# Both attention cores re-staged: wider score banks in the first, value products in halves of eight in the second, and two waits taken out of the stages before them

## The chip, the cores and the metric

The kernel runs on one core of one Trainium2 chip. The metric is the device time of one execution in microseconds (us). TensorE (PE) multiplies matrices into PSUM, VectorE (DVE) and ScalarE (ACT) work on what stands in PSUM and in SBUF, GpSimd (POOL) does small work and gathers, and SyncE (SP) issues the transfers between DRAM and the chip.

## The reference

A tower of two transformer blocks over 4 sequences of 512 tokens with 256 channels.

```python
h = tokens(x)                                  # a ternary table, gathered
h = h + attn0(layernorm(h))                    # 16 heads of 16, causal, layernorm of the output
h = h + experts(layernorm(h))                  # 8 experts, the best 2 of each token
h = h + attn1(layernorm(h))                    # 16 heads of 16, all keys, a bias by distance
h = h + signs(layernorm(h))                    # three layers of weights +1 and -1
...
att = q @ k.T * 0.25                           # attn0: -inf above the diagonal
att = softmax(att)                             # attn1: + rel_pos_bias[query - key]
o = att @ v
```

## The kernel before

The program is a row of stages. At the end of each, all engines meet at a barrier and the stage's semaphores are given back; the next stage starts behind that. Every engine works through its own list in order, and semaphores tie the lists together. The stages that matter here stand twice, as attn0 and attn1; in the trace both are called attn (numbers are left out of names).

**qkv** (`qkv_stage`). Sequence by sequence, the rows are normalised (DVE `xn`, L293), turned by TensorE and multiplied by the weights. Queries and keys are cut into three bfloat16 parts (`qk_parts`) and stored by SP into a DRAM scratch in 48 transfers (L409, three for each of four blocks of each sequence). From there they come back as stacks: `q` and `k` of [96 rows, 16 heads, 512], two buffers each, so the stacks of sequences 0 and 1 are loaded in this stage (`stacks.load`, L580) and those of 2 and 3 in the core that follows. For the causal core the key stacks have two rows more, all ones, which GpSimd writes here (`stacks.ones`, L590, two memsets of 2 x 8192). SP ends the stage by waiting for all 48 stores.

**The first core** (`causal_attention_stage`). A group is four heads of one sequence: 16 groups. For each group there are two passes over the scores. The first finds the minimum of each row: 16 units (4 query tiles of 128 rows, 4 heads), each one matmul of 128 to 512 columns into one of two banks `ps_s` (L678), which DVE lowers to one number (L786). The minima are turned, cut into two bfloat16 rows (`shift_high` on ACT, `shift_low` on DVE) and written by SP into the query stacks. The second pass multiplies keys by queries (`score_by_key`, L699) into one of two double banks `ps_t`, two heads at a time, so a step (one key tile) has two fills; ACT takes the exponential (L746), GpSimd clears what lies above the diagonal (L664), and `mix` (L710) multiplies by the values into `ps_o`. The first pass runs seven steps ahead (`LEAD`). `QUERY_TILE` says which query tile each of the four steps of a group scores.

**The second core** (`attention_stage`). Here 256 units (4 sequences, 4 groups, 4 query tiles, 4 heads) go through this chain: `score(n)` on TensorE into one of two banks (L864), `lower(n)` on DVE (adds the bias, finds the minimum, writes SBUF, L962), `exponential(n)` on ACT (L920), `turn(n)` on TensorE (four transposes into one of four banks, L873), `copy_out(n)` back to SBUF by ACT for even units (L928) and by DVE for odd ones (L971). When the four units of a query tile are copied, `mix` multiplies them by the values (L886, 16 matmuls, 32 records in the trace). `prob_t` has two halves, so a copy of a later tile has to wait until an earlier `mix` is done. After each group ACT takes `ps_o` out (`leave_psum`), TensorE turns it back (`turn_back`) and ACT writes it out (`heads_in_rows`).

The order of the second core's work is written out by the number n of the unit: TensorE does `turn(n)`, `score(n + 3)` and, where n % 4 is 3, `mix(n // 4 - 1)`; ACT does `exponential(n)` and, where n is even, `copy_out(n - 2)`; DVE does `lower(n)` and, where n is even, `copy_out(n - 3)`.

## Time and profile before

| what | value |
|---|---|
| median of 3 runs | 1482.76 us (1481.79 to 1484.39) |
| the profiled execution | 1482.67 us, its span 1480.9 us |
| TensorE, VectorE, ScalarE busy | 73%, 52%, 43% of the span |
| qkv of attn0, first row of `xn` to the core's first instruction | 126.99 to 221.52 us |
| first core, to its last ACT instruction | 221.52 to 400.01 us |
| qkv of attn1, first row of `xn` to the core's first instruction | 890.98 to 971.79 us |
| second core, to its last ACT instruction | 971.79 to 1250.10 us |

The time of an execution is the span plus 1.8 us that lies outside it. The busy shares are those of the whole program, which has stages with different limits, so each stage is read by itself.

### The profile page before, as it was taken

The numbers are of one execution on the slowest core, as the hardware profiler recorded it, in microseconds if no ns is written. First come the engines' busy times: TensorE is split into PE (matmuls) and PEld (weight loads), VectorE is DVE, ScalarE is ACT, GpSimd is POOL, SyncE is SP. The second block draws the span as 40 slices with busy tenths as digits, with TensorE's granted clock in tenths as the row PEclk, the third lists the DMA queues.
The fourth block names the chain that finished last, engine by engine and source line by source line (L and its number), as shares of the span: only waits on it lengthen the run. The fifth ranks groups of instructions, "written<-read, shape, count | busy, mean of one in ns | idle before, by whom it ended". The sixth has DMA issues, their size and how long they took to land. (4 is left out here: it accounts for less than half of the span.)

```text
span 1480.9 us, 23973 instructions
## 1 busy us (share of the span) xinstructions
PE 1081.7 (73%) x7606; PEld 716.1 (48%) x7607; DVE 770.6 (52%) x1972; ACT 636.7 (43%) x1219; POOL 236.6 (16%) x332
## 2 busy tenths in 40 slices
PE   0003818999755279999999718379999997579998
PEld 0002702333244246767667517247777775535554
DVE  2458617777377612222222166368888886453332
ACT  2441513666510023233333225369999996132221
POOL 4006001333353022222222101000000000410000
PEclk9997867999965589999999958779999999789999
DMA  9940791320095011110111045910303001100000
GB/s 352 431 173 24 236 275 28 81 66 2 18 373 140 0 57 32 32 35 28 35 35 29 22 139 167 275 69 2 87 17 72 2 2 32 31 1 15 14 14 15
DMA packets 71347, 128.08 MB, mean 86 GB/s; under 512 B 18456, under 2 KB 58912, under 8 KB 67936
## 3 DMA queue, kind: packets, MB, share of 16 engines
q1 hardware_dynamic: 66752, 114.70, 24.1%
q0 software_dynamic: 4512, 12.33, 2.6%
q8 instruction: 46, 0.75, 0.2%
q14 instruction: 37, 0.30, 0.1%
HBM read 92.40 MB, written 34.47 MB: 86 GB/s over the span
## 5 line engine op out<-in xcount | busy, mean ns | idle before, releaser
L962 DVE CUSTOM_DVE_ANT_0 attn_core_neg<-attn_core_ps_s,neg_rel 128x512 f32<-128x512 f32 x256 | 169.5, 688 | 51.9 <-PE attn_core_ps_s L864 51.8
L920 ACT ACTIVATE attn_core_prob<-attn_core_neg,attn_core_row_min 128x512 f32<-128x512 f32 x256 | 176.4, 720 | 40.1 <-DVE attn_core_row_min L962 39.9
L873 PE MATMUL attn_core_ps_t<-ident,attn_core_prob 128*128 128x128 f32 x1024 | 162.6, 282 | 11.9 <-ACT attn_core_prob L920 11.7
L873 PEld LDWEIGHTS attn_core_ps_t<-ident,attn_core_prob 128*128 128x128 f32 x1024 | 118.2, 142 | 58.4 <-ACT attn_core_prob L920 47.7
L1487 PE MATMUL experts_ps_h<-w_all,experts_x_t 128*128 x312 | 143.1, 602 | 1.2 <-ACT experts_x_t L1539 0.6
L1548 ACT ACTIVATE experts_h_t<-experts_ps_t,b1c 128x128 f32<-128x128 f32 x312 | 84.9, 383 | 136.1 <-PE experts_ps_t L1499 136.1
L1506 PE MATMUL experts_ps_y<-w_all,experts_h_t 128*128 x624 | 141.2, 379 | 2.1 <-ACT experts_h_t L1548 2.1
L786 DVE CUSTOM_DVE_ANT_0 attn_core_junk<-attn_core_ps_s,neg_causal 128x256 bf16<-128x256 f32 (+3 forms) x256 | 115.7, 489 | 42.0 <-PE attn_core_ps_s L678 38.5
L1506 PEld LDWEIGHTS experts_ps_y<-w_all,experts_h_t 128*128 128x128 f32 x624 | 115.6, 190 | 16.9 <-issue 2.8
L864 PE MATMUL attn_core_ps_s<-attn_k,attn_q 96*128 96x512 bf16 x256 | 98.8, 387 | 32.6 <-PEq L82 32.2
L1573 DVE COPY experts_h<-experts_ps_h 128x512 f32<-128x512 f32 x78 | 53.9, 691 | 130.4 <-PE experts_ps_h L1487 130.4
L746 ACT ACTIVATE attn_core_prob_t<-attn_core_ps_t 128x1024 f32<-128x1024 f32 (+3 forms) x128 | 88.0, 704 | 64.6 <-PE attn_core_ps_t L699 64.3
L678 PE MATMUL attn_core_ps_s<-attn_k,attn_q 96*128 96x256 bf16 (+3 forms) x256 | 70.5, 324 | 47.5 <-DVE attn_core_mins L796 33.1
L1705 PE MATMUL signs_ps_layer<-signs_ga_hi,signs_wb 128*128 128x512 f16 x256 | 97.0, 379 | 0.0
L1705 PE MATMUL signs_ps_layer<-signs_ga_lo,signs_wb 128*128 128x512 f16 x256 | 97.0, 379 | 0.0
L971 DVE COPY attn_core_prob_t<-attn_core_ps_t 128x512 f32<-128x512 f32 x128 | 87.9, 687 | 0.9 <-PE attn_core_ps_t L873 0.9
L1487 PEld LDWEIGHTS experts_ps_h<-w_all,experts_x_t 128*128 128x128 f32 x312 | 57.1, 193 | 59.4 <-issue 59.4
L664 POOL TENSOR_SCALAR_AFFINE_SELECT attn_core_prob_t<-attn_core_prob_t 128x256 f32<-128x256 f32 x128 | 51.9, 406 | 201.9 <-ACT attn_core_prob_t L746 201.8
L1581 DVE TENSOR_TENSOR experts_y<-experts_ps_y,experts_b2r 128x256 f32<-128x256 f32 x39 | 16.6, 425 | 125.4 <-PE experts_ps_y L1506 125.4
L928 ACT ACTIVATE attn_core_prob_t<-attn_core_ps_t 128x512 f32<-128x512 f32 x128 | 74.9, 585 | 2.6
L1464 POOL DMA_INDIRECT y_rows<-experts_y,scatter_row x39 | 38.5, 987 | 228.4 <-DVE experts_y L1581 228.4
L678 PEld LDWEIGHTS attn_core_ps_s<-attn_k,attn_q 96*128 96x128 bf16 x256 | 25.0, 98 | 93.7 <-DVE attn_core_mins L786 46.2
(255 smaller groups left out, 1807.0 us busy)
## 6 DMA issues: line engine op xcount, KB each, us to landing
embed_ring<-in_L_tok_weight SPq DMA_DIRECT2D x16, 2000.0 KB, 14.7
w_all<-in_L_ffn_w SPq DMA_DIRECT2D x16, 1024.0 KB, 13.1
qk_scratch<-attn_qkv_qk_parts SPq DMA_DIRECT2D x32, 384.0 KB, 4.7
...
```

The lines of the kernel that those rows point to most:

```text
L678: nc.tensor.matmul(ps_s[n % 2][:, 0:(i + 1) * P], q[b % 2][0:STACK, 4 * g + j, i * P:(i + 1) * P], k[b % 2][0:STACK, 4 * g + j, 0:(i + 1) ...
L746: nc.scalar.activation(prob_t[:, step % RING, 2 * p:2 * p + 2, 0:width], ps_t[m % 2][:, :, 0:width], ACT.Exp, scale=-1.0).then_inc(exped, 1)
L786: nc.vector.tensor_tensor_reduce(junk[:, n % 2, 0:width], ps_s[n % 2][:, 0:width], neg_causal[:, SEQ - width:], 1.0, BIG, ALU.add, ALU.min ...
L864: nc.tensor.matmul(ps_s[n % 2][:, 0:width[i]], q[b % 2][:, h, i * P:(i + 1) * P], k[b % 2][:, h, 0:width[i]], start=True, stop=True).then_ ...
L873: last = nc.tensor.transpose(ps_t[slot][:, kt * P:(kt + 1) * P], prob[:, slot, kt * P:(kt + 1) * P], ident[:])
L920: nc.scalar.activation(prob[:, slot, 0:width[i]], neg[:, slot, 0:width[i]], ACT.Exp, bias=row_min[:, slot:slot + 1], scale=-1.0).then_inc( ...
L962: nc.vector.tensor_tensor_reduce(neg[:, slot, 0:width[i]], ps_s[n % 2][:, 0:width[i]], neg_bias[:, lo:lo + width[i]], 1.0, BIG, ALU.add, A ...
L971: nc.vector.tensor_copy(prob_t[:, n // 4 % 2, n % 4, 0:width[i]], ps_t[slot][:, 0:width[i]]).then_inc(dve_copied, 1)
L1487: last = nc.tensor.matmul(ps_h[half][:], x_t[:, s, c, :], w1[:, bass.ds(e, 1), c, half * HALF:(half + 1) * HALF].rearrange("p a n -> p (a ...
L1506: last = nc.tensor.matmul(ps_y[:], h_t[:, s, m, :], w2[:, bass.ds(e, 1), m, :].rearrange("p a n -> p (a n)"), start=m == 0, stop=m == HC - 1)
L1548: last = nc.scalar.activation(h_t[:, s, m, :], ps_t[m // (HC // 2)][:, m % (HC // 2), :], ACT.Relu, bias=b1c[:, bass.ds(e * HC + m, 1)])
L1705: last = nc.tensor.matmul(ps[m % 4][:], w[:, k, m * P:(m + 1) * P], src[x][:, k, :], start=k == 0 and x == 0, stop=k == chunks - 1 and x == 1)
```

## The change

Four things are changed.

In the qkv stage, the ones of the key stacks come by two transfers from a tile of 2 x 512 that GpSimd sets, in place of the two memsets of 2 x 8192. `qk_parts` and the semaphores of the stores now belong to `Stacks` and outlive the stage: SP no longer waits for the stores at the stage's end, but in the core, before it loads the stacks of sequence 2 (and 3).

In the first core, the score banks hold as many units as fit: four of 128 columns, two of 256, one of 384 or 512. A group has 11 fills in place of 16, and both sides wait by fill (DVE, L786, and TensorE, L678). The order of query tiles is (2, 1, 0, 3). In the second pass the two narrow key tiles have one fill with all four heads, in place of two fills with two heads: 6 exponentials and 6 GpSimd instructions for a group in place of 8. `turn_minima` and `turn_back` move ahead of the second half of a step, `shift_high` ahead of the step's exponential.

In the second core, `mix` is split: the first two key tiles (8 matmuls) where n % 4 is 3, the other two where n % 4 is 1 of the next step. `turn_back` moves from n % 16 = 6 to 8, `leave_psum` from 5 to 6 and `heads_in_rows` from 9 to 11. `copy_out` and its wait are as they were.

```diff
-        qk_parts = st.sb("qk_parts", [P, QK, PARTS, SEQ], BF16)
+        qk_parts = stacks.parts
+        shift_ones = st.sb("shift_ones", [Stacks.SHIFT, SEQ], BF16)
...
-        stored = [st.sem(f"stored{m}") for m in range(QK)]
+        stored = stacks.stored
+        st.kept_sems += stored
...
+                if stacks.shifted:
+                    sp.wait_ge(shift_ones_set, count(1))
+                    for kk in stacks.k:
+                        sp.dma_start(kk[STACK:], shift_ones[:].unsqueeze(1).to_broadcast([Stacks.SHIFT, HEADS, SEQ])
+                                     ).then_inc(ones_in, 16)
...
-                for s in stored:
-                    sp.wait_ge(s, count(16 * STORES * SEQS))
+                if stacks.shifted:
+                    for n in range(len(stacks.k)):
+                        sp.wait_ge(ones_in, count(16 * n + 16))
...
-                if stacks.rows > STACK:
-                    stacks.ones(nc, pool, ones_set)
+                if stacks.shifted:
+                    nc.gpsimd.memset(shift_ones[:], 1.0).then_inc(shift_ones_set, 1)
...
-    def ones(self, nc, pool, done):
-        for n, k in enumerate(self.k):
-            pool.wait_ge(done, count(n + 1))
-            nc.gpsimd.memset(k[STACK:self.rows], 1.0).then_inc(done, 1)
+    def wait_stored(self, sp, b):
+        for s in self.stored:
+            sp.wait_ge(s, count(16 * STORES * (b + 1)))
...
-    QUERY_TILE = (1, 2, 3, 0)
+    QUERY_TILE = (2, 1, 0, 3)
+    PER_BANK = (4, 2, 1, 1)
+    FIRST_FILL = (0, 4, 6, 7)
+    FILLS = 11
+    KEY_FILLS = 6
+    FIRST_KEY_FILL = (0, 2, 4, 5, 6)
+    JUNK = 8
...
+        def score_fill(step, j):
+
+            i = QUERY_TILE[step % TPS]
+            return FILLS * (step // TPS) + FIRST_FILL[step % TPS] + j // PER_BANK[i]
+
+        def scores_of(step, j):
+
+            i = QUERY_TILE[step % TPS]
+            at = j % PER_BANK[i] * (i + 1) * P
+            return ps_s[score_fill(step, j) % 2][:, at:at + (i + 1) * P]
+
+        def units_through(fill):
+
+            group, r = fill // FILLS, fill % FILLS
+            position = max(x for x in range(TPS) if FIRST_FILL[x] <= r)
+            return 16 * group + 4 * position + (r - FIRST_FILL[position] + 1) * PER_BANK[QUERY_TILE[position]]
+
+        def halves(step):
+
+            return (0, 1) if step % TPS < 2 else (0,)
+
+        def heads_of(step, p):
+
+            return (2 * p, 2 * p + 1) if step % TPS < 2 else range(4)
+
+        def key_fill(step, p):
+
+            return KEY_FILLS * (step // TPS) + FIRST_KEY_FILL[step % TPS] + p
+
+        def key_fills_through(step):
+
+            return KEY_FILLS * (step // TPS) + FIRST_KEY_FILL[step % TPS + 1]
 
         st.begin()
...
-                        sp.wait_ge(keyed, count(2 * TPS * (group + 1)))
+                        sp.wait_ge(keyed, count(KEY_FILLS * (group + 1)))
+                        if g == 0:
+                            stacks.wait_stored(sp, b + 2)
...
-                        n = 4 * step + j
-                        if n >= 2:
-                            pe.wait_ge(lowered, count(n - 1))
-                        nc.tensor.matmul(ps_s[n % 2][:, 0:(i + 1) * P], q[b % 2][0:STACK, 4 * g + j, i * P:(i + 1) * P],
+                        fill = score_fill(step, j)
+                        if fill >= 2:
+                            pe.wait_ge(lowered, count(units_through(fill - 2)))
+                        nc.tensor.matmul(scores_of(step, j), q[b % 2][0:STACK, 4 * g + j, i * P:(i + 1) * P],
...
-                    kt, m, group = step % TPS, 2 * step + p, step // TPS
+                    kt, fill, group = step % TPS, key_fill(step, p), step // TPS
+                    width = SEQ - kt * P
                     if kt == 0 and p == 0:
                         pe.wait_ge(shift_in[group % 2], count(16 * Stacks.SHIFT * (group // 2 + 1)))
-                    if m >= 2:
-                        pe.wait_ge(exped, count(m - 1))
-                    for x in range(2):
-                        h = 4 * g + 2 * p + x
-                        last = nc.tensor.matmul(ps_t[m % 2][:, x, 0:SEQ - kt * P], k[b % 2][:, h, kt * P:(kt + 1) * P],
-                                                q[b % 2][:, h, kt * P:], start=True, stop=True)
+                    if fill >= 2:
+                        pe.wait_ge(exped, count(fill - 1))
+                    heads = heads_of(step, p)
+                    for x, j in enumerate(heads):
+                        h, per = 4 * g + j, len(heads) // 2
+                        at = x % per * width
+                        last = nc.tensor.matmul(ps_t[fill % 2][:, x // per, at:at + width],
...
-                        if p == 0 and 2 <= t < STEPS + 2:
+                        if p:
+                            continue
+                        if 2 <= t < STEPS + 2:
                             mix(t - 2)
-                    if (t + 3) % 4 == 0 and 0 <= t + 3 < STEPS:
-                        turn_minima((t + 3) // 4)
-                    if (t - 6) % 4 == 0 and t >= 6:
-                        turn_back((t - 6) // 4)
+                        if (t + 3) % 4 == 0 and 0 <= t + 3 < STEPS:
+                            turn_minima((t + 3) // 4)
+                        if (t - 6) % 4 == 0 and t >= 6:
+                            turn_back((t - 6) // 4)
 
             @block.scalar
...
+                    stacks.wait_stored(sp, b)
...
-                def mix(step):
+                def mix(step, half):
                     b, g, i, _ = unit(4 * step)
-                    pe.wait_ge(act_copied, count(2 * step + 2))
-                    pe.wait_ge(dve_copied, count(2 * step + 2))
-                    if i == 0 and step:
-                        pe.wait_ge(o_left, count(step // TPS))
-                    tiles = width[i] // P
-                    for kt in range(tiles):
+                    if half == 0:
+                        pe.wait_ge(act_copied, count(2 * step + 2))
+                        pe.wait_ge(dve_copied, count(2 * step + 2))
+                        if i == 0 and step:
+                            pe.wait_ge(o_left, count(step // TPS))
+                    for kt in (2 * half, 2 * half + 1):
                         for j in range(4):
                             last = nc.tensor.matmul(
                                 ps_o[32 * j:32 * j + 32, i * P:(i + 1) * P], v_rows[:, TPS * b + kt, 4 * g + j, :],
-                                prob_t[:, step % 2, j, kt * P:(kt + 1) * P], start=kt == 0, stop=kt == tiles - 1)
-                    last.then_inc(mixed, 1)
+                                prob_t[:, step % 2, j, kt * P:(kt + 1) * P], start=kt == 0, stop=kt == TPS - 1)
+                    if half:
+                        last.then_inc(mixed, 1)
 
                 def turn_back(group):
                     pe.wait_ge(o_left, count(group + 1))
...
-                    if n % 4 == 3 and n >= 4:
-                        mix(n // 4 - 1)
-                    if n % 16 == 6 and n >= 16:
+                    if n % 4 == 3 and n >= 7:
+                        mix(n // 4 - 1, 0)
+                    if n % 4 == 1 and n >= 9:
+                        mix(n // 4 - 2, 1)
+                    if n % 16 == 8 and n >= 16:
                         turn_back(n // 16 - 1)
-                mix(UNITS // 4 - 1)
+                mix(UNITS // 4 - 2, 1)
+                mix(UNITS // 4 - 1, 0)
+                mix(UNITS // 4 - 1, 1)
                 turn_back(GROUPS - 1)
...
-                    if n % 16 == 5 and n >= 16:
+                    if n % 16 == 6 and n >= 16:
                         leave_psum(n // 16 - 1)
-                    if n % 16 == 9 and n >= 16:
+                    if n % 16 == 11 and n >= 16:
                         heads_in_rows(n // 16 - 1)
                 copy_out(UNITS - 2)
```

On TensorE in the second core, before, the rows of four units of one query tile read as follows (t0 to t3 are the four banks of turned units, s0 and s1 the score banks, and x16 is one whole `mix`).

```order
L886 MATMUL attn1_core_ps_o<-attn1_core_prob_t,attn1_v_rows 32x128 x16
L873 MATMUL attn1_core_ps_t0<-ident,attn1_core_prob 128x128 x4
L864 MATMUL attn1_core_ps_s1<-attn1_k0,attn1_q0 128x512
L873 MATMUL attn1_core_ps_t1<-ident,attn1_core_prob 128x128 x4
L864 MATMUL attn1_core_ps_s0<-attn1_k0,attn1_q0 128x512
L873 MATMUL attn1_core_ps_t2<-ident,attn1_core_prob 128x128 x4
L864 MATMUL attn1_core_ps_s1<-attn1_k0,attn1_q0 128x512
L873 MATMUL attn1_core_ps_t3<-ident,attn1_core_prob 128x128 x4
L864 MATMUL attn1_core_ps_s0<-attn1_k0,attn1_q0 128x512
L886 MATMUL attn1_core_ps_o<-attn1_core_prob_t,attn1_v_rows 32x128 x16
```

At the same place, after the change:

```order
L949 MATMUL attn1_core_ps_o<-attn1_core_prob_t,attn1_v_rows 32x128 x8
L936 MATMUL attn1_core_ps_t0<-ident,attn1_core_prob 128x128 x4
L927 MATMUL attn1_core_ps_s1<-attn1_k0,attn1_q0 128x512
L936 MATMUL attn1_core_ps_t1<-ident,attn1_core_prob 128x128 x4
L927 MATMUL attn1_core_ps_s0<-attn1_k0,attn1_q0 128x512
L949 MATMUL attn1_core_ps_o<-attn1_core_prob_t,attn1_v_rows 32x128 x8
L936 MATMUL attn1_core_ps_t2<-ident,attn1_core_prob 128x128 x4
L927 MATMUL attn1_core_ps_s1<-attn1_k0,attn1_q0 128x512
L936 MATMUL attn1_core_ps_t3<-ident,attn1_core_prob 128x128 x4
L927 MATMUL attn1_core_ps_s0<-attn1_k0,attn1_q0 128x512
L949 MATMUL attn1_core_ps_o<-attn1_core_prob_t,attn1_v_rows 32x128 x8
```

The second half, which ends the `mix` of a query tile and releases its half of `prob_t`, now stands behind the turn of the second unit (t1) of the tile after next.

On GpSimd in the qkv stage of attn0, behind the inverse deviations, there now stand these two rows, and L590's two memsets are gone; the stage's `v_rows` memset was there before.

```order
L431 MEMSET attn0_v_rows 128x256x16
L433 MEMSET attn0_qkv_shift_ones 2x512
```

On SyncE, ahead of the first store of that stage (the row at the end), the two transfers of ones are new, and stand behind the loads of weights and biases.

```order
L403 DMA attn0_qkv_bv<-in_L0_attn_bv 128x256
L407 DMA attn0_k0<-attn0_qkv_shift_ones 2x16x512
L407 DMA attn0_k1<-attn0_qkv_shift_ones 2x16x512
L417 DMA qk_scratch0<-attn0_qk_parts 128x3x512
```

## Rows read from the trace of the kernel before

**Rows 1.** Windows: us; busy of PE, PEld, DVE, ACT, POOL; clock; DMA share.

```profile
250.00:300.00 50.00, 45.31 (x339) 18.59 (x339) 37.03 (x163) 31.18 (x55) 16.02 (x40) 1.00 0.30 76
971.80:1244.90 273.10, 261.52 (x3320) 193.05 (x3320) 241.27 (x639) 249.09 (x412) 0.00 (x0) 0.99 0.11 25
```

**Rows 2.** Timeline, the normalised rows and the memsets beside them: start, us, instruction.

```profile
126.99 17.47 DVE L293 TENSOR_SCALAR attn_qkv_xn<-resid,attn_qkv_mv,attn_qkv_rstd 128x256 f32 x4 [1.93 <-POOL attn_qkv_rstd L286]
130.03 13.97 POOL L590 MEMSET attn_k<- 2x8192 bf16 x2
...
890.98 4.08 DVE L293 TENSOR_SCALAR attn_qkv_xn<-resid,attn_qkv_mv,attn_qkv_rstd 128x256 f32 x4 [1.94 <-POOL attn_qkv_rstd L286]
```

**Rows 3.** Timeline, SP's stores in both qkv stages, and the cores' first instructions.

```profile
147.80 25.61 SPq L409 DMA_DIRECT2D qk_scratch<-attn_qkv_qk_parts  x24
...
196.40 17.45 SPq L409 DMA_DIRECT2D qk_scratch<-attn_qkv_qk_parts  x12
221.52 0.27 DVE L796 MEMSET attn_core_mins<- 128x256 f32 x1 [20.18 <-PEq L82]
...
898.41 25.80 SPq L409 DMA_DIRECT2D qk_scratch<-attn_qkv_qk_parts  x24
...
946.52 17.81 SPq L409 DMA_DIRECT2D qk_scratch<-attn_qkv_qk_parts  x12
971.82 1.01 PE L864 MATMUL attn_core_ps_s<-attn_k,attn_q 96*128 96x512 bf16 x2 [32.21 <-PEq L82]
```

**Rows 4.** Timeline, a change of stage at which no transfer is waited for.

```profile
399.60 0.41 ACT L763 ACTIVATE shared<-attn_core_ps_back 128x272 f32<-128x272 f32 x1 [0.75 <-PE attn_core_ps_back L721]
402.07 0.10 POOL L1037 MEMSET attn_out_minus_half<- 128x1 f32 x1 [4.35 <-POOLq L82]
```

**Rows 5.** The first core: timeline, and one row of the waits.

```profile
237.10 1.06 PE L699 MATMUL attn_core_ps_t<-attn_q,attn_k 98*128 98x512 bf16 x2
...
299.61 0.64 PE L710 MATMUL attn_core_ps_o<-attn_core_prob_t,attn_v_rows 128*32 128x256 f32 x8
...
309.86 0.64 PE L710 MATMUL attn_core_ps_o<-attn_core_prob_t,attn_v_rows 128*32 128x256 f32 x8
...
DVE attn_core_junk L786 <- PE attn_core_ps_s L678: 38.5, 79, 0.9
```

**Rows 6.** The second core: timeline of one query tile, and two single instructions of ACT.

```profile
1102.58 0.39 ACT L939 ACTIVATE shared<-attn_core_ps_back 128x272 f32<-128x272 f32 x1
...
1104.40 1.38 ACT L920 ACTIVATE attn_core_prob<-attn_core_neg,attn_core_row_min 128x512 f32<-128x512 f32 x2 [0.35 <-DVE attn_core_row_min L962]
1105.17 0.66 PE L873 MATMUL attn_core_ps_t<-ident,attn_core_prob 128*128 128x128 f32 x4 [0.23 <-ACT attn_core_prob L920]
1105.66 0.38 PE L864 MATMUL attn_core_ps_s<-attn_k,attn_q 96*128 96x512 bf16 x1
1105.68 0.58 ACT L928 ACTIVATE attn_core_prob_t<-attn_core_ps_t 128x512 f32<-128x512 f32 x1
1105.97 1.08 PE L886 MATMUL attn_core_ps_o<-attn_core_prob_t,attn_v_rows 128*32 128x128 f32 x32
1106.26 1.34 ACT L920 ACTIVATE attn_core_prob<-attn_core_neg,attn_core_row_min 128x512 f32<-128x512 f32 x2
1106.99 0.66 PE L873 MATMUL attn_core_ps_t<-ident,attn_core_prob 128*128 128x128 f32 x4
1107.48 0.38 PE L864 MATMUL attn_core_ps_s<-attn_k,attn_q 96*128 96x512 bf16 x1
1107.68 0.60 ACT L928 ACTIVATE attn_core_prob_t<-attn_core_ps_t 128x512 f32<-128x512 f32 x1
1107.90 0.69 DVE L962 CUSTOM_DVE_ANT_0 attn_core_neg<-attn_core_ps_s,neg_rel 128x512 f32<-128x512 f32 x1 [0.46 <-PE attn_core_ps_s L864]
1108.63 1.38 ACT L920 ACTIVATE attn_core_prob<-attn_core_neg,attn_core_row_min 128x512 f32<-128x512 f32 x2 [0.35 <-DVE attn_core_row_min L962]
...
1115.61 0.60 ACT L935 ACTIVATE attn_core_o_rows<-attn_core_ps_o 128x512 f32<-128x512 f32 x1
```

46 lines of the change are left out of this document (28 added, 18 removed).

## The prediction

> **What bounds the kernel now.** I read the timeline at the edges of four stages, then the windows and waits inside both cores. The chain that ended last lies in the last stage, untouched, so every microsecond of an earlier stage counts in full: each ends at a barrier.
>
> The qkv stage of attn0 has a hole. Its four normalised rows take 17.47 us (126.99 to 144.46), while GpSimd writes the ones of the key stacks from 130.03 to 144.00; in attn1, with no such memset, the same four rows take 4.08 [rows 2]. SP's first store follows 20.81 us behind the first row in attn0 (147.80 - 126.99) and 7.43 in attn1 (898.41 - 890.98); from the first store to the end of the last issue both take the same, 66.05 and 65.92 us [rows 3]. Then SP waits for the last stores: the cores start at 221.52 and 971.82, 7.67 and 7.49 us behind the last issue's end at 213.85 and 964.33 [rows 3].
>
> In the first core nothing is full: of 50 us, TensorE is busy 45, DVE 37, ACT 31 [rows 1]. A group takes 10.25 us (299.61 to 309.86), and DVE waits 38.5 us in all for scores [rows 5]. It is a chain of short handovers between TensorE and DVE.
>
> In the second core ACT is busy 249 of 273 us and TensorE 262 [rows 1]. The 64 query tiles take 273.1 / 64 = 4.27 us each. One tile shows what makes that time [rows 6]: the exponential of its fourth unit (1104.40), its turn (1105.17), the score (1105.66), the whole `mix` (1105.97), the next turn (1106.99), the next score (1107.48), DVE (1107.90), the next such exponential (1108.63). The steps are 0.77 + 0.49 + 0.31 + 1.02 + 0.49 + 0.42 + 0.73 = 4.23. `mix` is in this circle with all its 1.02 us.
>
> **The change part by part.** The sum is made against the profiled execution, 1482.7 us (span 1480.9), which is the median of the runs, 1482.76, but for 0.1.
>
> *Memsets.* With 13.97 us of memset gone, the first store follows as in attn1: 20.81 - 7.43 = 13.4 us earlier [rows 3]. The new memset of 2 x 512 is a sixteenth of one of 2 x 8192 (13.97 / 2 / 16 = 0.44 us) [rows 2] and stands behind the same `v_rows` memset as in attn1; I charge 0.3. The two transfers of ones are issued while SP waits for its first store anyway. Gain 13.1, between 12.5 and 13.9. The Trainium skill (SBUF — State Buffer, "SBUF: two separate sides") says that the port which DVE and GpSimd share is held for a whole instruction, so that the other is blocked fully; by that the small memset costs up to its whole 0.44, and the sum would be 0.1 us longer. The 17.47 us beside 13.97 of memset agree with a full block.
>
> *Stores not waited for.* The stage now ends when SP has issued the last store, still at 213.85 and 964.33 on the old clock, since issue is held back by the queue. A stage change with nothing to wait for takes from 400.01 (399.60 + 0.41) to 402.07: 2.1 us, say 2.3 [rows 4]. So 7.67 - 2.3 = 5.4 and 7.49 - 2.3 = 5.2: gain 10.6. The ends are 0 (the barrier waits for the transfers anyway) and 11.1. What was covered by the wait: the stores now drain in the core's first microseconds. Nobody there needs the queue; the first shift rows go out only shortly before the first `score_by_key` at 237.10, 15 us into the core [rows 5], and the stacks of sequence 2 later still.
>
> *First core.* DVE and TensorE do the same arithmetic. What goes is handovers: a single narrow unit was lowered faster than TensorE could be told and answer, and two banks covered one unit; now 11 fills replace 16, and the second pass has 6 handovers in place of 8. DVE works 37.0 / 50 of 10.25 = 7.6 us a group [rows 1, 5], some of it overlapped records; waits of 38.5 us are 2.4 a group. Following the new order by hand, DVE and TensorE take turns at being late: the four 512 and four 384 fills are bound by DVE, the steps with the 512 and 384 wide `mix` by TensorE, which leaves some 2 of the present 2.4 us. I take 0.45 off a group, 16 x 0.45 = 7.2, and 1.3 at the head, where the 28 units before the first `score_by_key` now hold one tile of 512 in place of two. The shift chain has less slack than before (shift_high stands behind leave_psum, and then come two transfers) and may eat a part. Gain 8.5; ends 2 (the 11 fills wait as long as 16 did) and 20 (half of DVE's 38.5 us gone).
>
> *Second core.* With half a `mix` the circle above shrinks by 0.51 to 3.7 us. But the change closes another. `copy_out` of a tile's first unit waits until the `mix` of the tile two before is done (`n // 4 - 1`, unchanged). That `mix` used to be finished a unit before the tile began. Its second half now stands behind the turn of the tile's second unit, which needs that unit's exponential; and ACT has the copy just one exponential later. So, from the start of the second unit's exponential (1106.26 is one): 0.77 to its turn, 0.49 to the score, 0.31 to the half, 0.60 until it is done, 0.05 for the semaphore: 2.22 us, where ACT would be ready after 1.42 (1107.68 - 1106.26), less if nothing held it [rows 6]. ACT stands still for 0.8 to 0.95, with everything behind it: copy to exponential 0.58 (1106.26 - 1105.68), two exponentials 1.28 (1105.68 - 1104.40), the other copy 0.58, back at the second unit's exponential: 2.22 + 0.58 + 1.28 + 0.58 = 4.66 us. A like path over TensorE (fourth unit's turn, score, first half 0.51, first unit's turn and score, then the second unit's turn) comes to 4.73 to 4.8. I take 4.7 in place of 4.27.
>
> The half's 0.60 is not in the trace. Below: half of 1.08, 0.54. Above: one record of some 0.27 and half of the rest, 0.67. I take the middle.
>
> ACT's slack used to absorb the work done once a group; now it lies on the circle: `leave_psum` 0.5, `heads_in_rows` 0.3 (0.60 and 0.39, overlapping the next by 0.1) [rows 6], `turn_back` 0.4 like a turn: 1.2 a group. The core: 62 tiles x 4.7 + 2 x 4.27 + 15 x 1.2 = 318 us, where it was 273: 45 us more. Ends: 31 (4.6 a tile, extras 0.7: 285 + 9 + 11 = 305) and 52.
>
> *Sum.* 1482.7 - 13.1 - 10.6 - 8.5 + 45 = 1495.5 us.
>
> **The rivals.**
>
> *Faster.* The copy finds its `mix` done and only the shorter circle counts. What remains is ACT's own work: 4.27 less its wait of 0.35, 3.9 [rows 6]. For it: the wait of 0.35 stands in every tile. Against: the order and the wait are written out, and the steps of the new circle are all rows. 62 x 0.35 = 22 us less: 1482.7 - 32.2 - 22 = 1428. It decides when the new circle is under 4.27; and the whole change breaks even when a tile takes (273.1 + 32.2 - 8.5 - 18) / 62 = 4.5 us with the extras in full.
>
> *The stores are waited for all the same,* at the barrier, or the cores' first loads are late by as much: 1495.5 + 10.6 = 1506.
>
> *The first core gains what DVE waits:* 20 in place of 8.5: 1484.
>
> *The first core gains next to nothing,* since the shift chain or GpSimd's wider instruction now holds TensorE: 1502.
>
> *The clock.* The granted clock is 1.00 in the first core with TensorE busy 45 of 50 us and 0.99 in the second with 262 of 273 [rows 1], that is 2.4 GHz. With 0.9 us of standstill a tile it could fall to 1.2 GHz in places; each tile there would take the 3.6 us of TensorE's work once more, at 62 tiles over 200 us. The pauses of the first core, as long, have not done it. The Trainium skill (TensorE: Matmul & The Clock Gate, "A second HAM failure mode: psum-queue depth-cycling") tells of a kernel whose small idles between groups made the clock go up and down; by it the kernel would be well over 1550 us, and no row here bears it out.
>
> **How the numbers follow.** Forecast 0.58; stores waited for 0.11; first core gains 20: 0.08; gains next to nothing 0.08; faster 0.12; clock 0.03. The likeliest gives 1495.5. Its own range is 1481 (second core 31) to 1508 (second core 52, first core 3). The range for 8 in 10 is 1477 to 1510: it leaves out the faster rival, the clock and a little of the edges. About 0.2% (3 us) can be told from no change. Slower: all of the stores' rival and of the small gain, most of the forecast and half of the 1484 case, 0.79. Same: 0.07. Faster: 0.14.
>
> **What would show it.** The four `xn` rows of attn0 take about 4.1 us and the first store comes 7.7 behind them. The cores begin 2 to 2.5 us behind SP's last issue. In the first core a group takes 9.8 us. In the second, ACT waits before L928 (now L996) for TensorE's `mix`, about 0.9 us, 62 times; DVE no longer waits 0.46 for scores at the old place; a tile takes 4.7 us and the clock stays 1.00. I am wrong if ACT's copies wait for nothing, if a tile takes less than 4.5 us, or if the first core's group goes under 9.3.

## The result: slower by 2.3%, 1516 us where 1495.5 was forecast

| what | before | after |
|---|---|---|
| median | 1482.28 us (4 executions, 1478.93 to 1484.39) | 1516.28 us (4 executions, 1506.25 to 1524.73) |
| ratio, 95% interval | | 1.0229 [1.0163, 1.0294] |
| profiled execution | 1482.67 | 1506.25, the quickest of the four |
| second time, other chip | 1482.47 | 1516.88, ratio 1.0213 [1.0190, 1.0236] |
| first core | 221.52 to 400.01, 178.5 us | 203.11 to 382.81, 179.7 us |
| second core | 971.79 to 1250.10, 278.3 us | 947.10 to 1276.82, 329.7 us |

The executions after the change spread over 18 us, those before over 5. So two things are asked: where the profiled 23.6 us come from, and where the others lose 10 us more. The stages that were changed account for 28.8 us of the profiled execution: 23.8 less at the edges, 1.2 more in the first core, 51.4 more in the second. The stages that were left alone were 5.2 us shorter in it. They differ by as much elsewhere: with the same edges, the stretch between the cores takes 564.3 to 570.2 us in the profiles, and what follows the second core takes 226.8 to 230.8.

**The edges of the qkv stages** did as forecast. Timeline of after: start, length, engine, line, operation; in brackets the idle time before, and what ended it.

```profile
126.89 4.54 DVE L293 TENSOR_SCALAR attn_qkv_xn<-resid,attn_qkv_mv,attn_qkv_rstd 128x256 f32 x4 [1.93 <-POOL attn_qkv_rstd L286]
129.80 0.51 POOL L433 MEMSET attn_qkv_shift_ones<- 2x512 bf16 x1
...
134.77 1.58 SPq L417 DMA_DIRECT2D qk_scratch<-attn_qk_parts  x3
...
183.37 17.24 SPq L417 DMA_DIRECT2D qk_scratch<-attn_qk_parts  x12
...
203.11 0.27 DVE L858 MEMSET attn_core_mins<- 128x256 f32 x1 [14.79 <-PEq L82]
...
927.05 18.15 SPq L417 DMA_DIRECT2D qk_scratch<-attn_qk_parts  x12
...
947.10 1.01 PE L927 MATMUL attn_core_ps_s<-attn_k,attn_q 96*128 96x512 bf16 x2 [26.89 <-PEq L82]
```

The four rows take 4.54 us where they took 17.47 [rows 2], the first store is at 134.77 in place of 147.80 [rows 3], 13.0 earlier, and the core begins at 203.11, 2.5 us behind the end of SP's last issue (183.37 + 17.24 = 200.61). In attn1 that distance is 1.9 us (927.05 + 18.15 = 945.20, to 947.10). That is 5.2 and 5.6 us less than before.

**The second core.** The waits of after between 947 and 1277 us (in total, times, longest), then one tile:

```profile
ACT attn_core_prob_t L996 <- PE attn_core_ps_o L949: 80.7, 62, 1.7
DVE attn_core_neg L1030 <- PE attn_core_ps_s L927: 76.7, 79, 15.6
```

```profile
1103.03 0.60 ACT L996 ACTIVATE attn_core_prob_t<-attn_core_ps_t 128x512 f32<-128x512 f32 x1 [1.68 <-PE attn_core_ps_o L949]
...
1103.52 0.71 ACT L988 ACTIVATE attn_core_prob<-attn_core_neg,attn_core_row_min 128x512 f32<-128x512 f32 x1
...
1104.29 0.65 PE L936 MATMUL attn_core_ps_t<-ident,attn_core_prob 128*128 128x128 f32 x4 [0.58 <-ACT attn_core_prob L988]
...
1104.78 0.38 PE L927 MATMUL attn_core_ps_s<-attn_k,attn_q 96*128 96x512 bf16 x1
...
1105.09 0.65 PE L949 MATMUL attn_core_ps_o<-attn_core_prob_t,attn_v_rows 128*32 128x128 f32 x16
...
1105.66 0.66 PE L936 MATMUL attn_core_ps_t<-ident,attn_core_prob 128*128 128x128 f32 x4
...
1106.15 0.38 PE L927 MATMUL attn_core_ps_s<-attn_k,attn_q 96*128 96x512 bf16 x1
1106.38 0.60 PE L936 MATMUL attn_core_ps_t<-ident,attn_core_prob 128*128 128x128 f32 x4
...
1106.81 0.38 PE L927 MATMUL attn_core_ps_s<-attn_k,attn_q 96*128 96x512 bf16 x1
...
1107.12 0.64 PE L949 MATMUL attn_core_ps_o<-attn_core_prob_t,attn_v_rows 128*32 128x128 f32 x16
...
1107.89 0.60 ACT L996 ACTIVATE attn_core_prob_t<-attn_core_ps_t 128x512 f32<-128x512 f32 x1 [1.06 <-PE attn_core_ps_o L949]
```

The copy at 1107.89 waits for the half `mix` of 1107.12, as forecast; from copy to copy it is 4.86 us. ACT waits 62 times, 1.3 us in the mean. The rows hold the whole circle: from the copy (1103.03) to the exponential of the fourth unit and its turn 1.26 us, then score 0.49, first half 0.31, turn 0.57, score 0.49, turn 0.23, score 0.43, second half 0.31, and 0.77 until the next copy, together 4.86. The second unit's turn (1106.38) follows the score before it without a wait, so TensorE's own order closes the circle there, and not that unit's exponential.

DVE waits longer for scores, too: between 1000 and 1240 us 59 times, 45.9 us in all, where it was 57 times and 27.0 us. The 15.6 us in the second row of waits is the start of the core.

No engine is full in either core; the three rows of windows below are the first core (two) and the second. Columns: stretch, length, busy time (instructions) of PE, PEld, DVE, ACT and POOL, granted clock, share of the DMA engines, GB/s.

```profile
250.00:300.00 50.00, 42.68 (x336) 17.89 (x339) 35.09 (x154) 28.84 (x44) 13.83 (x29) 1.00 0.25 70
320.50:350.86 30.36, 26.71 (x210) 11.18 (x208) 21.76 (x99) 17.94 (x27) 8.68 (x18) 1.00 0.01 2
...
1000.00:1100.00 100.00, 85.94 (x1041) 55.85 (x1042) 78.78 (x196) 74.60 (x129) 0.00 (x0) 1.00 0.14 33
```

**The first core** did not get shorter. Its groups, from one `leave_psum` to the next, worked out of the trace (us):

```
before   10.25 10.25 10.25 10.25 10.26 10.26 10.25 10.26 10.25 10.25 10.26 10.26
after    10.12 11.57 10.12 11.26 10.12 10.65 10.12 10.96 10.12 10.12 10.12 10.12
```

DVE's waits for scores in three steady groups, before (318.00 to 348.76) and after (320.50 to 350.86):

```profile
DVE attn_core_junk L786 <- PE attn_core_ps_s L678: 7.7, 15, 0.9
```

```profile
DVE attn_core_junk L848 <- PE attn_core_ps_s L731: 8.6, 12, 1.2
```

There are 4 waits a group in place of 5, and each is longer. The steady group gained 0.13, not 0.45, and four groups take 0.5 to 1.5 more. Here is the head of one, which begins with SP's issue of the shift rows:

```profile
244.84 1.14 SPq L695 DMA_DIRECT2D attn_q<-attn_core_shift  x2
...
245.98 0.42 DVE L848 CUSTOM_DVE_ANT_0 attn_core_junk<-attn_core_ps_s,neg_causal 128x256 bf16<-128x256 f32 x1 [1.17 <-PE attn_core_ps_s L731]
246.01 0.28 PE L731 MATMUL attn_core_ps_s<-attn_k,attn_q 96*128 96x128 bf16 x2
...
246.22 0.85 PE L767 MATMUL attn_core_ps_o<-attn_core_prob_t,attn_v_rows 128*32 128x384 f32 x8
...
247.00 0.28 PE L731 MATMUL attn_core_ps_s<-attn_k,attn_q 96*128 96x128 bf16 x2
247.32 0.29 DVE L848 CUSTOM_DVE_ANT_0 attn_core_junk<-attn_core_ps_s,neg_causal 128x128 bf16<-128x128 f32 x1 [0.56 <-PE attn_core_ps_s L731]
...
249.11 0.61 PE L755 MATMUL attn_core_ps_t<-attn_q,attn_k 98*128 98x512 bf16 x2 [1.83 <-DMA attn_q<-attn_core_shift]
...
249.97 0.69 DVE L848 CUSTOM_DVE_ANT_0 attn_core_junk<-attn_core_ps_s,neg_causal 128x512 bf16<-128x512 f32 x1 [1.72 <-PE attn_core_ps_s L731]
```

TensorE stands still for 1.83 us until the shift rows have landed, and DVE behind it. In most groups they land 2.28 us behind the end of `shift_low` and the first `score_by_key` begins 0.05 behind that: the chain has no slack left. In the groups 3, 5, 7, 9 and 14 (counted from 0) they take 3.3 to 4.3 us. Before the change groups 5, 7 and 14 were late too (3.2 to 3.6), but there the first `score_by_key` began 1.2 us behind the landing in most groups, so that little was lost (one wait of 0.19 us).

At the head of the core little came of the 1.3 us: from the core's first instruction to the first `leave_psum` it takes 30.1 us in place of 30.5, as TensorE waits 1.94 us for the first shift rows (at 217.5), where it did not wait before.

### The profile page after: what moved, and what is told of

Same layout as the page of the kernel before. It is cut to its first block and busy times, and to the rows that moved or that the text cites. A ratio compares the mean times of both kernels' runs of the same rounds, so it can differ in the third digit from the quotient of the medians.

```text
span 1504.5 us, 23896 instructions
## 1 busy us (share of the span) xinstructions
PE 1087.7 (72%) x7606; PEld 699.4 (46%) x7607; DVE 769.9 (51%) x1972; ACT 623.8 (41%) x1187; POOL 217.6 (14%) x299
## 3 DMA queue, kind: packets, MB, share of 16 engines
q1 hardware_dynamic: 66820, 114.76, 23.6%
## 5 line engine op out<-in xcount | busy, mean ns | idle before, releaser
L1030 DVE CUSTOM_DVE_ANT_0 attn_core_neg<-attn_core_ps_s,neg_rel 128x512 f32<-128x512 f32 x256 | 175.2, 692 | 82.4 <-PE attn_core_ps_s L927 76.7
L936 PEld LDWEIGHTS attn_core_ps_t<-ident,attn_core_prob 128*128 128x128 f32 x1024 | 112.3, 141 | 100.5 <-ACT attn_core_prob L988 70.3
L848 DVE CUSTOM_DVE_ANT_0 attn_core_junk<-attn_core_ps_s,neg_causal 128x384 bf16<-128x384 f32 (+3 forms) x256 | 112.9, 488 | 47.9 <-PE attn_core_ps_s L731 47.1
L806 ACT ACTIVATE attn_core_prob_t<-attn_core_ps_t 128x1024 f32<-128x1024 f32 (+1 forms) x96 | 82.5, 877 | 72.4 <-PE attn_core_ps_t L755 72.3
L731 PE MATMUL attn_core_ps_s<-attn_k,attn_q 96*128 96x384 bf16 (+3 forms) x256 | 65.2, 321 | 40.6 <-DVE attn_core_mins L858 27.5
L949 PE MATMUL attn_core_ps_o<-attn_core_prob_t,attn_v_rows 128*32 128x128 f32 x2048 | 81.9, 279 | 0.0
L717 POOL TENSOR_SCALAR_AFFINE_SELECT attn_core_prob_t<-attn_core_prob_t 128x256 f32<-128x256 f32 (+1 forms) x96 | 46.3, 482 | 203.9 <-ACT attn_core_prob_t L806 203.9
```

The costliest lines, as they stand in the source:

```text
L806: nc.scalar.activation(prob_t[:, step % RING, heads[0]:heads[-1] + 1, 0:width].rearrange("p (x y) t -> p x y t", x=2), ps_t[fill % 2][:, : ...
L848: nc.vector.tensor_tensor_reduce(junk[:, n % JUNK, 0:width], scores_of(step, j), neg_causal[:, SEQ - width:], 1.0, BIG, ALU.add, ALU.min, ...
L936: last = nc.tensor.transpose(ps_t[slot][:, kt * P:(kt + 1) * P], prob[:, slot, kt * P:(kt + 1) * P], ident[:])
L949: last = nc.tensor.matmul(ps_o[32 * j:32 * j + 32, i * P:(i + 1) * P], v_rows[:, TPS * b + kt, 4 * g + j, :], prob_t[:, step % 2, j, kt * ...
L1030: nc.vector.tensor_tensor_reduce(neg[:, slot, 0:width[i]], ps_s[n % 2][:, 0:width[i]], neg_bias[:, lo:lo + width[i]], 1.0, BIG, ALU.add, A ...
```

## The experiments

Fifteen runs. "Edges" below is the kernel before with the two edits of the qkv stages. The diffs show only what matters for the question. lead8, fetch40, chain_early, turns_late, score_fills, four_at_once and back_late have the whole `mix` of the kernel before in the second core, so they compare with core2_old (1462.62 us, steady group 10.12 us in the first core).

### The parts alone

**edges**: both cores as before, with the wait for the stores in front of the loads of sequence 2 and 3.

```diff
-                if stacks.rows > STACK:
-                    stacks.ones(nc, pool, ones_set)
+                if stacks.shifted:
+                    nc.gpsimd.memset(shift_ones[:], 1.0).then_inc(shift_ones_set, 1)
...
-                for s in stored:
-                    sp.wait_ge(s, count(16 * STORES * SEQS))
```

> The kernel before with only the two edits of the qkv stages (ones by two transfers, the last stores waited for in the core). What the stages showed: memset -13.0, first core begins 2.5 us behind SP's last issue -5.2, second core 1.9 behind -5.6, so 1482.3 - 23.8 = 1458.5 us, with both cores' own length unchanged (178.5 and 278.3 us). Rival: the stores that still drain when the first core begins take the shift rows' time in the queue, and that is what ate the first core's gain: then the first core is 7 to 10 us longer here, and the time about 1467.

1457.82 us against 1480.04, ratio 0.9849 [0.9830, 0.9869]: 22.2 us. The forecast 23.7 stands, and the rival, a first core 7 to 10 us longer, falls. The first core took 179.8 us, 1.3 more than before, in its last groups; it was so in the three other kernels with these edges and the old first core (180.2 to 180.4). In all four, 3.4 us of these last groups ran at 1.2 GHz (0.50), where the kernel before had 1.00 until its core's end:

```profile
374.20:377.60 3.40, 3.40 (x23) 1.49 (x16) 0.00 (x0) 1.28 (x3) 1.04 (x3) 0.50 0.02 5
```

TensorE is busy through the whole of that stretch, so half the clock for 3.4 us can cost up to 1.7, which covers the 1.3 of this kernel and, but for 0.2, the 1.9 of the longest.

**core1_only**, the kernel before with the change's `causal_attention_stage`, less this:

```diff
-                        if g == 0:
-                            stacks.wait_stored(sp, b + 2)
```

> The kernel before with only the first core's edits (fills, key fills, the order of query tiles, the moved turns and shift_high). My theory: the edits themselves gain nothing, because TensorE's wait for the shift rows and the turns ahead of the scores take back what fewer handovers give: 1483.5 us (1481 to 1486), the first core 179.7 us long against 178.5. Rival (the prediction's step holds, and in the whole change it is lost only to the stores that drain in the core): 1482.3 - 8.5 = 1474.

1484.93 us (12 executions, 1478.60 to 1491.20), ratio 1.0031 [1.0015, 1.0048]: 4.9 us slower with no stores draining, so the rival falls. In the profiled execution the first core took 184.4 us, with 10 us at 1.2 GHz in it. The executions spread over 12.6 us, those before over 6.8.

**core2_only**, the kernel before with the change's `attention_stage`, less this:

```diff
-                    stacks.wait_stored(sp, b)
```

> The kernel before with only the second core's edits. My theory: the closed circle makes a tile 4.86 us, the core 329.7 in place of 278.3: 1482.3 + 51.4 = 1534 us in the quickest execution, ACT waits 80 us in 62 pieces before its copies; and if the spread of the whole change (10 to 18 us above its quickest execution, at a lower mean clock) comes from this core, the median here is 1540 to 1550 and its mean clock is lower in just these executions. Rival: the circle costs the forecast 45, 1527, and the spread comes from the first core: then all executions here lie within 0.2% of each other.

1533.51 us (1531.60 to 1534.71), ratio 1.0362 [1.0346, 1.0378]: 53.5 us, group 20.40, and executions within 0.2%. The second core has nearly the whole loss and none of the spread.

**core2_old**, the change but for the split of `mix`:

```diff
-                    if n % 4 == 3 and n >= 7:
-                        mix(n // 4 - 1, 0)
-                    if n % 4 == 1 and n >= 9:
-                        mix(n // 4 - 2, 1)
+                    if n % 4 == 3 and n >= 4:
+                        mix(n // 4 - 1)
```

> The whole change but for the second core's split of mix, which is as before. My theory: 1482.3 - 23.8 + 1.2 = 1459.7 us (1457 to 1462), with executions within 0.3% of each other. Rival (the first core's stall in some executions, not the second core's, lowers the clock): some executions lie 10 us and more above the others.

1462.62 us, but from 1454.80 to 1472.55: the spread is here. By the parts the change should cost 53.5 + 4.9 - 22.2 = 36.2 us; it cost 34.0 and 34.4.

### Where the clock falls

**again**, the change unedited:

> The whole change once more. The theory puts the executions above its quickest (1506 us) down to late shift rows and a clock that falls for some 10 us inside the first core: the profile of an execution above 1510 then shows a stretch at 1.2 GHz between 205 and 385 us and none in the second core, whose group stays 20.4 us. Rival (the second core's standstills lower the clock): the stretch lies between 945 and 1275 us and groups there take more than 20.4.

1516.88 us (1509.51 to 1519.48). The profiled execution (span 1517.7) shows three windows of the first core and this wait:

```profile
226.00:247.00 21.00, 17.64 (x138) 7.27 (x136) 14.71 (x68) 11.96 (x18) 5.79 (x12) 1.00 0.35 91
247.00:261.00 14.00, 13.36 (x58) 5.20 (x59) 5.96 (x22) 5.31 (x7) 2.26 (x5) 0.52 0.12 36
261.00:271.00 10.00, 8.76 (x69) 3.57 (x67) 7.01 (x33) 5.98 (x9) 2.89 (x6) 0.99 0.30 79
```

```profile
PE attn_core_ps_t L755 <- DMA attn_q<-attn_core_shift: 1.9, 1, 1.9
```

Behind one late landing the clock is 1.2 GHz (0.52) for about 14 us: TensorE does 58 matmuls there, where it does 138 in 21 us otherwise. The groups beside it take 14.47, 12.27 and 13.40 us. The first core is 189.4 us long, 9.7 more than in the execution above; the second, 330.4, with its group at 20.40 and the clock at 1.00. Of the 13.2 us between the two profiled executions, 9.7 are the first core's; 5.4 more lie between the cores and 0.6 in the second, and 2.5 fewer ahead of and behind them; why those stages differ was not looked for.

Over all profiles there are eight such stretches (10 to 14 us each), in five kernels with this first core or one close to it; each begins between 0.1 us ahead of and 1.8 behind the end of a wait of 1.4 us or more for shift rows. Of 24 waits of 1.3 us and more past the first group these are eight; behind five others the clock fell for 3.4 to 6.8 us, and behind eleven it did not fall. So such a wait makes a fall likely, but not certain. Nor does it take such a wait: in edges, ring3, half_at_0, ring3_at_0 and four_at_once the clock fell once, for 3.4 us, within 0.6 us behind a wait of 0.89 to 1.18 us of TensorE for ACT's `leave_psum` in the last groups. The kernel before, core2_only, score_fills, chain_early and back_late had such waits and no fall. No kernel whose longest wait for shift rows past the first group was under 1.3 us had a fall of 10 us.

The Trainium skill (TensorE: Matmul & The Clock Gate, "HAM oscillation — how this bites in real kernels") says that waits for transfers between bursts of matmuls bring the clock down again and again; the rows of the first core agree in 13 of the 24 waits. In the second core's standstills, up to 1.3 us long on TensorE, it never fell.

**lead8**: the first pass, `turn_minima` and `shift_high` one step earlier.

```diff
-    LEAD = 7
+    LEAD = 8
```

> All but the second core's split (median 1462.6 us, 1454.8 to 1472.6, some executions with 10 us at 1.2 GHz inside the first core), with the first pass, the turn of the minima and shift_high one step earlier, which gives the shift rows 2.5 us more. My theory (TensorE's waits for the shift rows lengthen some groups from 10.12 to 11.5 us, and where they fall together the clock drops): no wait for the shift rows, all steady groups 10.1 us, no stretch of 1.2 GHz inside the core, all executions within 0.3% and the median 1453 to 1457. Rival (the clock drops because TensorE is less busy in every group, 42.7 of 50 us): executions still spread over 10 us, median 1460 and more.

1463.53 us (1462.66 to 1466.17), ratio 0.9886 [0.9871, 0.9901]. No wait for the rows, no fall, a spread of 0.25%: so far my theory. In the profile no landing was late either, so the larger slack was not put to the test there. And the steady group was 10.78 us with the other order of work, so the median missed my 1453 to 1457. TensorE was busy for a smaller share than in the change:

```profile
250.00:350.00 100.00, 82.48 (x638) 35.62 (x638) 67.42 (x308) 55.65 (x83) 26.57 (x55) 1.00 0.17 45
```

82.5% with the clock at 1.00 throughout, where the change has 85.4%: the rival, that TensorE was less busy in every group, falls. What is left are the single waits.

### Why shift rows land late

Two stretches of the change's trace by DMA queue (packets, MB, share), around the late landing above and around the one before it, on time:

```profile
q1 hardware_dynamic: 170, 0.40, 48.7%
q8 instruction: 1, 0.02, 2.6%
```

```profile
q1 hardware_dynamic: 96, 0.14, 26.2%
```

The one packet of q8 has 16384 bytes and lasts from 246.68 to 247.92. The second row's packets of 256 bytes start from 246.64 on, 15 of them by 246.78; the last at 247.90, when the packet of instructions ends. The trace counts the landing of a row in 16 steps: 15 are there at 247.10, the last at 249.07. Why 1.15 us more pass behind the last packet is not shown. Counted over all 17 profiles, 16 landings each:

```
                                     16 KB of instructions moved between
                                     the second issue's end and the landing
                                          yes      no
landed over 3.0 us behind shift_low        59       3
landed within 3.0 us                        4     206
```

In all 59 late landings of the first column only one or two of the 32 steps of the two rows were late, and the others there at most 2.34 us behind `shift_low`, as in the groups on time: one part of the transfer was held up, not the queue as a whole. In the three of the second column more steps were late. In the 59, the packet takes 0.88 to 1.49 us. The Trainium skill (Runtime: NRT & Kernel Launch, "Instruction fetch mechanics") says that an engine's instructions come in 16 KiB blocks by DMA while it runs, and that the cost is mostly hidden. The size agrees; hidden it is only where nothing small and urgent stands behind it.

**fetch40**: 40 more waits in TensorE's list.

```diff
                 turn.on_tensor(nc, pe, 0, lambda j: xn[:, j, :], ident)
+                if stacks.shifted:
+                    for _ in range(40):
+                        pe.wait_ge(w_hi_ready, count(1))
```

> All but the second core's split, with 40 more waits (on a count long reached) in TensorE's list in the qkv stage of attn0, where TensorE is idle. In the traces each late landing of a shift row lies beside one transfer of 16 KB of instructions that takes 1.0 to 1.4 us, and these come once in about two groups of TensorE's instructions. My theory (the fetches of TensorE's instructions delay the rows): 40 instructions move the fetches some 3 us ahead against the groups, so that the fetches that now begin 1.0 to 1.9 us behind shift_low's end begin ahead of it, at most one or two of the 16 landings are late, and the median is 1452 to 1458 with little spread. Rival (the late landings come from something else): again five or so are late, in the same groups, and the median is 1460 to 1465.

1465.20 us (1464.23 to 1466.95), ratio 0.9895 [0.9876, 0.9914]: the time is the rival's (1460 to 1465). The landings of groups 7 and 9 were on time now, with their fetches 2.4 and 3.0 us ahead of the end of `shift_low`; but group 1 was late (its fetch at 224.11 is beside its landing at 226.30), and 3, 5, 12 and 14 too, each with its fetch. The lateness followed the fetches, but they did not all move by the 3 us I had reckoned; why, was not settled.

**chain_early**: `shift_high` ahead of `leave_psum`, `shift_low` ahead of the step's first two units.

```diff
+                    if (t + 3) % 4 == 0 and 0 <= t + 3 < STEPS:
+                        shift_high((t + 3) // 4)
                     if (t - 5) % 4 == 0 and t >= 5:
                         leave_psum((t - 5) // 4)
...
-                    lower(step, 0)
                     if step >= 5 and step % TPS == 1:
                         shift_low(step // TPS - 1)
+                    lower(step, 0)
```

> All but the second core's split (median 1462.6 us; steady group 10.12 us, with the shift rows landing 2.28 us behind shift_low and the first score_by_key 0.05 behind that; in 5 of 16 groups they land 1.0 to 2.0 later), with shift_high ahead of leave_psum and shift_low ahead of the step's first two units. My theory (the shift chain is TensorE's circle in the first core): the chain ends 0.5 to 0.7 us earlier, the steady group is 9.6 to 10.0 us, late groups cost 0.7 less, the clock falls in fewer executions, median 1450 to 1457. Rival (TensorE's own order sets the 10.12, and the chain is only just in time): the steady group stays 10.1, only the late groups gain, median 1456 to 1460.

1454.79 us (1454.02 to 1456.82), ratio 0.9831 [0.9815, 0.9848]. Three groups landed late, the longest wait past the first group was 0.60 us, no fall, the first core 177.3 us. But the steady group is 10.26, so my theory that the chain sets it falls: in the steady group it had only been just in time.

### What sets the steady group

**turns_late** (`turn_minima` and `turn_back` behind the second half of a step, `shift_high` behind the exponential):

```diff
-                        if p:
-                            continue
-                        if 2 <= t < STEPS + 2:
+                        if p == 0 and 2 <= t < STEPS + 2:
                             mix(t - 2)
```

> All but the second core's split, with turn_minima and turn_back back behind the second half of a step and shift_high back behind the exponential. Theory of the moved turns (mix of 512 and turn_back ahead of the second pair of scores keep DVE waiting 1.2 us in each group): the steady group falls from 10.12 to about 9.6 us if the shift rows still come in time. Rival (the shift rows' chain is as late or later): steady groups 10.5 us and more, median 1465 and more, more stretches of 1.2 GHz.

1465.45 us (1459.38 to 1472.84), ratio 0.9878 [0.9858, 0.9898]. The steady group is 10.02, 0.10 less and not 0.5; six landings late, with 1.4 to 2.2 us of wait each, four falls of the clock, two of them of 10 us. Each side had a part of it.

**score_fills** (of the first core's edits only the score banks and the order of query tiles):

```diff
-    KEY_FILLS = 6
-    FIRST_KEY_FILL = (0, 2, 4, 5, 6)
+    KEY_FILLS = 8
+    FIRST_KEY_FILL = (0, 2, 4, 6, 8)
```

> All but the second core's split, and in the first core only the score fills and the order of query tiles: the second pass with 8 fills, the turns and shift_high as before the change. Theory A (the fewer key fills and the wide instructions cost what the score fills gain): the steady group is 9.6 to 9.9 us, the median 1450 to 1456. Theory B (the score fills themselves give next to nothing; the whole gain of 0.13 is theirs): the steady group is 10.1 to 10.3, and with more slack in the shift chain no fall of the clock, 1456 to 1460.

1456.98 us (1454.19 to 1458.57), ratio 0.9838 [0.9820, 0.9855]; steady group 10.14. Theory B has the time and the group, but not in that the score fills have all of the gain: they give 0.11 (10.25 to 10.14). turns_late differs from this kernel in the key fills alone, and its group is 10.02: the fewer key fills give 0.12. The turns and `shift_high` moved ahead cost 0.10 (10.02 to 10.12). The 0.13 is the sum of the three.

**four_at_once**: chain_early, and the four scores of 128 columns, which share a bank, are issued together.

```diff
                         if t + LEAD < STEPS:
-                            score(t + LEAD, p)
+                            if QUERY_TILE[(t + LEAD) % TPS] == 0:
+                                if p == 0:
+                                    score(t + LEAD, 0)
+                                    score(t + LEAD, 1)
+                            else:
+                                score(t + LEAD, p)
```

> chain_early (median 1454.8 us, steady group 10.26 us), with the four scores of 128 columns, which share one bank, issued together ahead of mix, not two ahead and two behind it. DVE waits for the whole fill, and mix of 384 columns (0.85 us) stands between its halves. Theory (the wider fills merged handovers but put other work of TensorE inside a fill, and that is why the first core's group did not shrink): the steady group is 9.5 to 9.9 us, the median 1448 to 1452. Rival (DVE is only late elsewhere then, and the sum stays): the group stays 10.1 to 10.3 and the median within 0.2% of 1454.8.

1451.71 us (1449.48 to 1453.05), ratio 0.9788 [0.9772, 0.9803]; the steady group is 9.70 and the first core 173.4 us. This is what the rows above show at 246.01 to 247.32: two scores of 128, then 0.85 us of `mix`, then the other two, and only then may DVE begin. DVE's waits for scores in three groups, of chain_early and of this kernel:

```profile
DVE attn_core_junk L848 <- PE attn_core_ps_s L731: 9.3, 12, 1.4
```

```profile
DVE attn_core_junk L853 <- PE attn_core_ps_s L731: 7.6, 12, 1.4
```

That is 1.7 us less in three groups, 0.57 a group, and the group is 0.56 shorter.

**back_late**: chain_early with `turn_back` behind the second half.

```diff
                         if p:
+                            if (t - 6) % 4 == 0 and t >= 6:
+                                turn_back((t - 6) // 4)
                             continue
```

> chain_early with turn_back behind the second half of its step, as before the change. Theory (mix of 512 columns and turn_back, 1.06 + 0.66 us, stand ahead of the second pair of scores and keep DVE waiting; with the turns late the steady group was 10.02 in place of 10.12): the steady group is 10.0 to 10.15 us and the median 1452 to 1454. Rival (what moves is only where TensorE waits): 10.26 and 1454.8.

1454.97 us (1451.08 to 1460.76), ratio 0.9811 [0.9786, 0.9836]; steady group 10.21, between the two and nearer the rival: where TensorE waits is moved, little else. The executions spread over 9.7 us, though the profiled one (1457.47) has no fall of the clock in the first core and no wait for the rows over 0.71 us past the first group. So a part of a spread like this comes from elsewhere.

### The split of mix without its wait

**ring3**: edges, the split, and three tiles of `prob_t`.

```diff
-        prob_t = st.sb("prob_t", [P, 2, 4, SEQ], F32)
+        prob_t = st.sb("prob_t", [P, 3, 4, SEQ], F32)
...
-                    if n >= 8:
-                        act.wait_ge(mixed, count(n // 4 - 1))
+                    if n >= 12:
+                        act.wait_ge(mixed, count(n // 4 - 2))
```

> The edges' kernel (1457.8 us, second core's group 17.03 us) with the second core's split as in the change, but prob_t with three tiles in place of two, so that a copy waits for the mix of the tile three before. My theory (the split costs only through the copies' wait for mix): ACT's 80.7 us of waits for mix are gone, the circle of the fourth unit is 3.7 us and ACT's own work 3.9 a tile, so a group takes 16.0 to 16.7 us and the kernel 1441 to 1453. Rival (splitting mix costs by itself, by TensorE's order or the halves' drain): a group stays above 17.03, and the kernel above 1458.

1461.60 us (1460.47 to 1462.66), ratio 0.9866 [0.9851, 0.9881]. The waits are gone and the group falls from 20.40 to 17.47; so the wait was worth 2.93 of the 3.37 us a group. The rest is the rival's: even without it a group stays above 17.03. Waits from 975 to 1225 us, a window, and two units of ring3:

```profile
ACT attn_core_o_rows L954 <- PE attn_core_ps_o L900: 10.6, 15, 0.7
```

```profile
1000.00:1100.00 100.00, 96.86 (x1216) 67.21 (x1215) 90.31 (x231) 89.53 (x150) 0.00 (x0) 1.00 0.26 61
```

```profile
1105.63 0.64 PE L900 MATMUL attn_core_ps_o<-attn_core_prob_t,attn_v_rows 128*32 128x128 f32 x16
...
1106.20 0.66 PE L887 MATMUL attn_core_ps_t<-ident,attn_core_prob 128*128 128x128 f32 x4
...
1107.66 0.64 PE L900 MATMUL attn_core_ps_o<-attn_core_prob_t,attn_v_rows 128*32 128x128 f32 x16
```

TensorE is full (96.9%): two units take 1107.66 - 1105.63 = 2.03, a tile 4.07, and once in a group 1.2 us more come on top, of which ACT waits 0.7 for the half in front of `leave_psum`. Before, a tile took 4.23 [rows 6] and a group 17.03, so these extras had cost only 0.1.

**half_at_0**: edges and the split, the second half one unit earlier.

```diff
-                    if n % 4 == 1 and n >= 9:
+                    if n % 4 == 0 and n >= 8:
                         mix(n // 4 - 2, 1)
```

> The edges' kernel with the second core's split, the second half of mix one unit earlier, where n % 4 is 0, and two tiles of prob_t. My theory (the wait comes from where the second half stands): that half is then done before ACT reaches its copy, the tile is bound by ACT's own work and TensorE's path, 3.9 to 4.1 us, a group 16.2 to 17.0, the kernel 1445 to 1457. Rival (the half at 0 only moves into the same circle by the first unit's turn): a tile 4.3 to 4.6 us, the kernel 1462 to 1480.

1464.57 us (1463.24 to 1468.73), ratio 0.9898 [0.9882, 0.9914]; group 17.63. Where the half stands is worth 2.77 of the 3.37 us by itself, so the wait came from there; but the tile (4.41 with the extras) and the time are the rival's, and ACT still waits for `mix` 43 times, 15.7 us in all.

**ring3_at_0**: both of these edits together.

> The edges' kernel with the split mix, three tiles of prob_t and the second half where n % 4 is 0. With three tiles alone a tile took 4.08 us and the group 17.47, of which ACT waited 0.7 for leave_psum's mix half. My theory (TensorE is full at 4.08 a tile, and what is left is the work once a group): the half is done before leave_psum, the group is 16.6 to 17.0, the kernel 1451 to 1457. Rival (two halves in consecutive units cost TensorE more, as half_at_0 with 17.63 hints): the group stays 17.3 to 17.7, the kernel 1460 to 1465.

1460.60 us (1457.38 to 1462.69), ratio 0.9859 [0.9837, 0.9882]; group 17.22, inside neither range, the time the rival's. No split that was tried comes under the 17.03 of the whole `mix`.

## Why the prediction was wrong

It named the right direction and missed its range: 1516 where 1477 to 1510 was given. Term by term:

- **Memsets, -13.1:** measured 13.0. The four rows took 4.54 us, 0.46 more than in attn1 [rows 2], beside a memset of 0.51: it cost nearly its whole length and not the 0.3 that was charged.
- **Stores, -10.6:** measured 5.2 + 5.6 = 10.8. The rival in which they are waited for all the same fell. Both edges by themselves: 22.2 us for 23.7.
- **First core, -8.5: this step failed.** It was +1.2 in the quickest execution and 4.9 in the median of core1_only. "The 11 fills wait as long as 16 did" was given as the far end, and it was the case: DVE waits 2.9 us a group in 4 pieces where it waited 2.6 in 5. I counted handovers and did not look at what TensorE has to do inside a wide fill; four_at_once got 0.56 a group back from that alone. The sum of the steady group was 0.13 and not 0.45, and the early turns took 0.10 of what the fills gave. And the sentence that the shift chain "may eat a part" had no price. The first `score_by_key` began 1.2 us behind most landings before, 0.05 after, against landings up to 2.0 us late. The rival of 1502, with 0.08, had the small gain and named this chain; it was right for the late groups, but chain_early shows that the chain does not set the steady one.
- **The clock, a rival with 0.03, placed in the wrong core.** "The pauses of the first core, as long, have not done it" was the failed sentence: the longest pauses of TensorE before were 0.9 us, two of them, in the last groups, and in four kernels with the old first core one of the same pauses had 3.4 us at 1.2 GHz behind it; the change made new ones of up to 2.1 us. In the profiled execution of again the first core is 9.7 us longer by late rows and falls together, and the median lies 10 us above the quickest execution.
- **Second core, +45:** the wait was there, at its place and 62 times, but of 1.3 us and not 0.9. The size was off: 51.4 us in the profile, 53.5 in core2_only. Of the two paths in the prediction it is the one over TensorE, which had 4.73 to 4.8, that closes, at 4.86; the one over the second unit's exponential (4.66), on which the text dwells, does not. The copy begins 0.77 behind the half's start and not 0.65: no row stood behind the 0.05 for the semaphore, and from the half's end (1107.12 + 0.64) to the copy it is 0.13. 62 x 0.16 = 9.9 more. The extras are 20.40 - 4 x 4.86 = 1.0 a group, not 1.2; 15 x 0.2 = 3 less.
- **The faster rival, 1428,** would have been wrong without the wait too: it reckoned with ACT's 3.9 us, but ring3 shows TensorE at 4.07. Rows 1 had it already: TensorE was busy 261.52 us for 64 tiles, 4.09 each.

From the forecast's +12.8 to the parts' +36.2: 8.5 from the second core, 13.4 from the first, 1.5 from the edges.

four_at_once is quicker than both kernels: 1451.71 us, 30.8 less than the kernel before in the same runs. It keeps the change's edges and fills, the whole `mix`, the earlier shift chain and the four scores together.
